# A graph-attention layer on one core: adding the target's score and the mask on POOL, and leaving DVE the rest of the softmax

**Profiler page.** How to read it: one execution, slowest core, us unless ns; L and a number is a source line. 1 busy time by engine, 2 the same in 40 slices (tenths; PEclk the granted TensorE clock), 3 DMA queues, 4 the chain that set the end, 5 groups by cost and what they waited for, 6 DMA issues and landing times.

```text
span 1603.3 us, 49688 instructions
## 1 busy us (share of the span) xinstructions
PE 1359.4 (85%) x22245; PEld 992.1 (62%) x22245; DVE 1004.7 (63%) x1519; ACT 681.5 (43%) x1600; POOL 130.5 (8%) x102
## 2 busy tenths in 40 slices
PE   4969999996499999999997898838888886888885
PEld 3959988886244454454445898825656654566564
DVE  5389999999200010000114898888888887888874
ACT  3236666664110000001111000047777777777776
POOL 1511011100000000000000000021111110111000
PEclk9999999998799999999997999968999998899998
DMA  6628787756779699869971776400000000000000
GB/s 207 222 82 242 220 248 218 233 150 160 229 258 409 228 345 325 300 215 373 301 281 44 201 208 202 136 29 13 13 13 13 13 13 8 12 13 14 26 3 24
DMA packets 214641, 250.30 MB, mean 156 GB/s; under 512 B 43578, under 2 KB 146487, under 8 KB 214294
## 3 DMA queue, kind: packets, MB, share of 16 engines
q1 hardware_dynamic: 210422, 236.52, 45.5%
q0 software_dynamic: 4000, 10.54, 2.1%
HBM read 197.88 MB, written 49.14 MB: 154 GB/s over the span
## 4 chain that ended last, share of the span: by engine, by line
PE 44%; DVE 27%; DVEq 12%; DMA 7%; issue 4%; ACT 4%; SPq 1%; POOL 0%; ACTq 0%; POOLq 0%
PE bank L682 25%; DVE Lq L1351 7%; DVEq L1304 5%; PE bank L609 4%; DVE L L1166 4%; DVE Hx L1358 3%; PE bank L749 3%; DVE Hw L1176 3%; PE bank L719 2%; DVEq L1366 2%; PE bank L579 2%; DVEq L1171 2%; DMA hib<-slp 2%; PE bank L760 2%; DMA drow<-in_dst,rowi 2%
## 5 line engine op out<-in xcount | busy, mean ns | idle before, releaser
L1014 ACT COPY Att<-bank 128x400 f32<-128x400 f32 x800 | 336.7, 525 | 121.7 <-PE bank L749 120.0
L749 PE MATMUL bank<-Hx,Lq 64*128 64x100 f16 x6400 | 229.7, 218 | 96.6 <-DVE Hx L1358 91.0
L749 PEld LDWEIGHTS bank<-Hx,Lq 64*128 64x128 f16 x6400 | 170.6, 100 | 176.8 <-DVE Hx L1358 103.6
L760 PE MATMUL bank<-Att,xa 128*32 128x128 f32 x5000 | 222.2, 295 | 0.0
L609 PE MATMUL bank<-L,Hw 128*52 128x128 bf16 x4800 | 167.9, 225 | 35.6 <-DVE Hw L1176 27.4
L1358 DVE TENSOR_TENSOR Hx<-Hq,wdup 128x3328 f16<-128x3328 f16 x100 | 184.7, 1889 | 3.7
L609 PEld LDWEIGHTS bank<-L,Hw 128*52 128x52 bf16 x4800 | 144.7, 108 | 45.4 <-DVE Hw L1176 38.8
L894 ACT COPY rows<-bank 116x512 f32<-116x512 f32 x200 | 117.8, 589 | 119.3 <-PE bank L609 105.1
L719 PE MATMUL bank<-Tp,lob 128*128 128x100 bf16 x2418 | 152.9, 211 | 15.9 <-DVE sel L1290 13.7
L719 PEld LDWEIGHTS bank<-Tp,lob 128*128 128x128 bf16 x2418 | 148.3, 99 | 19.7 <-DVE sel L1290 11.3
L682 PE MATMUL bank<-pieces,xs 128*128 128x512 f32 (+1 forms) x350 | 137.2, 552 | 17.8 <-DMA pieces<-adj 17.8
(11 more groups left out here) (175 smaller groups left out, 1359.1 us busy)
## 6 DMA issues: line engine op xcount, KB each, us to landing
pieces<-adj SPq DMA_DIRECT2D x90, 1280.0 KB, 8.9
adj<-rows SPq DMA_DIRECT2D x100, 416.0 KB
lob<-slp SPq DMA_DIRECT2D x26, 992.0 KB, 6.3
ea<-in_edge_attr SPq DMA_DIRECT2D x25, 992.0 KB, 8.5
hib<-slp SPq DMA_DIRECT2D x78, 64.0 KB, 4.8
pieces<-adj SPq DMA_DIRECT2D x15, 320.0 KB, 3.1
lh_d<-dup SPq DMA_DIRECT2D x25, 64.0 KB, 4.3
lhd<-lh_d SPq DMA_DIRECT2D x25, 64.0 KB, 1.8
```

What stands on the lines that cost most here:

```text
L749: m = pe.matmul(bank[i % 3 * 2 + d][:, v * H * NB:(v + 1) * H * NB].rearrange("p (h i) -> p h i", h=H), Lq[n % 2][rows, pp, :], Hx[n % 2][ ...
L760: m = pe.matmul(bank[7][h * HD:(h + 1) * HD, 0:P], xa[:, i, h * HD:(h + 1) * HD], Att[j % 2][:, h * NB + i, :], start=(i == 0), stop=(i == ...
L1014: m = act.copy(o[:, d, :, :], bank[i % 3 * 2 + d][:, 0:4 * H * NB].rearrange("p (q i) -> p i q", q=4))
```

**Old kernel.**

| | us |
|---|---|
| median of 3 runs | 1601.72 (1601.37 to 1603.68) |
| profiled execution | 1605.02 |
| its span, first to last instruction | 1603.3 |
| PE busy | 1359.4 (85%) |
| DVE busy | 1004.7 (63%) |
| ACT busy | 681.5 (43%) |
| POOL busy | 130.5 (8%) |

**Task.**

```python
h = (node_features @ W_node.T).reshape(num_nodes, H, HD)
e = (edge_features @ W_edge.T).reshape(num_edges, H, HD)
att = jnp.sum(jnp.concatenate([h[src], h[tgt], e], axis=-1) * a, axis=-1)
att = jnp.where(att > 0, att, 0.2 * att)
m = jnp.maximum(segment_max(att, tgt), 0.0)
ex = jnp.exp(att - m[tgt])
denom = segment_sum(ex, tgt) + (num_edges - deg)[:, None] * jnp.exp(-m)
h_prime = segment_sum((ex / denom[tgt])[:, :, None] * h[src], tgt)
x = _layernorm(x + h_prime)
```

**Modification.** POOL gets a function of its own for each block: it multiplies the mask with 3e38 into a tile below, adds the target's score to the gathered scores (am), and adds below to that (lg, two buffers). It interleaves this with its gathers: gather j now stands behind the logits of block j - 2 on POOL's queue. DVE waits for lg and begins with the leaky step. The mask is thus added before the leaky step; a masked slot still has a value so low that its exponential is 0. Two semaphores are new (lg_step, lg_ready), and so are the tiles lg and below.

```diff
+            def logits_of(j):
+
+                pool.wait_ge(s[f"zr{j % 3}"], 16 * (j // 3 + 1))
+                if j:
+                    pool.wait_ge(s["lg_ready"], j)
+                pool.tensor_scalar(below[:, :], negb[:, j, :], GONE, None, ALU.mult)
+                pool.tensor_tensor(am[:, 0, :, :], zr[:, j % 3, :, :].rearrange("p u h -> p h u"),
+                                   sdst[:, j, :].rearrange("p (h o) -> p h o", o=1).broadcast_to([P, H, U]), ALU.add).then_inc(s["lg_step"], 1)
+                pool.wait_ge(s["lg_step"], j + 1)
+                if j >= 2:
+                    pool.wait_ge(s["s1_sb"], j - 1)
+                pool.tensor_tensor(lg[:, j % 2, :, :], am[:, 0, :, :], below[:, :].rearrange("p (o u) -> p o u", o=1).broadcast_to([P, H, U]),
+                                   ALU.add).then_inc(s["lg_ready"], 1)
+
             def attention():
                 pool.wait_ge(s["z_out"], 16 * (NH + 1))
-                for j in range(NB):
+                for j in range(NB + 2):
+                    if j >= 2:
+                        logits_of(j - 2)
+                    if j >= NB:
+                        continue
                     if j >= 3:
-                        pool.wait_ge(s["s1_sb"], j - 2)
+                        pool.wait_ge(s["lg_step"], j - 2)
                     pool.indirect_dma_start(out=zr[:, j % 3, :, :].rearrange("p u f -> p (u f)"), out_offset=None, in_=z_d,
...
             def logits_of(j):
                 v = j % 2
-                dve.wait_ge(s[f"zr{j % 3}"], 16 * (j // 3 + 1))
+                dve.wait_ge(s["lg_ready"], j + 1)
                 if j >= 2:
                     dve.wait_ge(s["e_sb"], j - 1)
-                dve.tensor_tensor(am[:, 0, :, :], zr[:, j % 3, :, :].rearrange("p u h -> p h u"),
-                                  sdst[:, j, :].rearrange("p (h o) -> p h o", o=1).broadcast_to([P, H, U]), ALU.add)
-                dve.drain()
-                dve.scalar_tensor_tensor(out=am[:, 1, :, :], in0=am[:, 0, :, :], scalar=0.2, in1=am[:, 0, :, :], op0=ALU.mult, op1=ALU.max)
-                dve.drain()
-                dve.scalar_tensor_tensor(out=am[:, 0, :, :], in0=negb[:, j, :].rearrange("p (o u) -> p o u", o=1).broadcast_to([P, H, U]),
-                                         scalar=GONE, in1=am[:, 1, :, :], op0=ALU.mult, op1=ALU.add)
-                dve.drain()
-                dve.tensor_reduce(mx[:, 0, :], am[:, 0, :, :], AX.X, ALU.max)
-                dve.drain()
-                dve.tensor_tensor(am2[:, v, :, :], am[:, 0, :, :],
+                dve.scalar_tensor_tensor(out=am[:, 1, :, :], in0=lg[:, v, :, :], scalar=0.2, in1=lg[:, v, :, :], op0=ALU.mult, op1=ALU.max)
+                dve.drain()
+                dve.tensor_reduce(mx[:, 0, :], am[:, 1, :, :], AX.X, ALU.max)
+                dve.drain()
+                dve.tensor_tensor(am2[:, v, :, :], am[:, 1, :, :],
                                   mx[:, 0, :].rearrange("p (h o) -> p h o", o=1).broadcast_to([P, H, U]), ALU.subtract)
```

More of the change, by code:

```diff
@@ L172, in build @@
             zr = sb("zr", [P, 3, U, H], F32, c)
-            am = sb("am", [P, 2, H, U], F32, c)
+            am, lg = sb("am", [P, 2, H, U], F32, c), sb("lg", [P, 2, H, U], F32, c)
+            below = sb("below", [P, U], F32, c)
             am2, ex = sb("am2", [P, 2, H, U], F32, c), sb("ex", [P, 2, H, U], F32, c)
@@ L191, in build @@
             bc0 bc1 bc2 bc3 bh0 bh1 bh2 bh3 lt_ready p4_ps p4_sb  z_ready z_out z_pad pad_out
-            zr0 zr1 zr2 lhd0 lhd1 lhd2 s1_sb e_sb zhi_sb zlo_sb q_ps wdup_sb hx_ready set_ps set_sb pr_ps oT_sb t_ps fin_sb y_sb outs scale_sb
+            zr0 zr1 zr2 lhd0 lhd1 lhd2 lg_step lg_ready s1_sb e_sb zhi_sb zlo_sb q_ps wdup_sb hx_ready set_ps set_sb pr_ps oT_sb t_ps fin_sb y_sb outs scale_sb
             g_init g_ld g_zeroed g_x0 g_keys g_bc g_in0 g_in1 g_in2 g_in3 g_in4 g_armed g_msgs g_arg g_ex g_tot g_news g_out
```

**Estimate beforehand.** DVE's logits were taken to bound the attention cycle: 27.1 us removed from DVE, less 12.6 for stops of Hx and 1.0 at the start, is 13.5 us off, giving 1588.2 us, range 1579 to 1606.

**Outcome.** The edit saved 1.0% of the run time.

| | before | changed |
|---|---|---|
| median of the runs | 1602.7 us (1601.4 to 1604.1) | 1587.3 us (1584.6 to 1590.5) |
| ratio | | 0.990 (95%: 0.988 to 0.992) |
| profiled execution | 1605.0 us | 1589.9 us |
| its span | 1603.3 us | 1588.1 us |

The kernel became 1.0% faster: 15.4 us by the medians, 15.2 us between the two profiled executions. The range of the ratio leaves out 1, and the runs of the two kernels do not overlap.

What follows compares the result with a forecast made beforehand.

Steps and rivals of the forecast that it cites:

- The bound and the cycle: Attention stage: DVE's logits are on the path in all 23 cycles of 20.2 us; removing two steps saves 1.18 us each.
- POOL's adds: Two 128x256 adds per block on POOL, each taken as 0.60 us, within 0.49 to 1.20 us.
- The price x: Odd half's Hx after Lq: DVE waits for POOL's lg add, 0.60 us (0 to 1.20) in 21 cycles, 12.6 us.
- the sign that I had set: Gap between odd Lq and its Hx: 0.08 us plus x expected; staying at 0.08 us would mean the first rival holds.
- The PE limit: PE's wait before the odd half, 0.69 us in 17 cycles, caps DVE's saving; said not to bite at 0.58 us.
- my forecast case: x from 0.3 to 0.95 us on the odd half's Hx: 1585.5 to 1596 us, chance 0.52.
- the first rival: PE takes over: POOL waits, DVE never (x = 0), PE's wait caps the gain; 17.8 us off, 1583.9 us, chance 0.22.
- PE's wait before the odd half: PE before the odd half's Hx: its wait was to be 0.1 us where it was 0.69.
- The start: First blocks of attention: DVE's leaky step comes late behind POOL's gathers and adds; loss 1.0 us, at most 2.5 us.
- below and am in the cover: POOL's below and am run beside finish and weights_of, where DVE waits 0.99 us for wdup; costed at nothing.
- The sum: Whole kernel: 27.1 - 12.6 - 1.0 = 13.5 us off, giving 1588.2 us.
- The slower rival: Between Lq and the odd half's first Hx: lg add holds Hx longer than it saves; 1612.8 us at x = 1.7, chance 0.16.

Runs made afterwards that it cites:

- e1: The kernel before without the target's score and the mask anywhere, POOL only gathering: 1580.8 us, ratio 0.984.
- e4: The kernel before with only the target's score added on POOL, right behind the gather, and the mask kept on DVE: 1601.9 us, ratio 1.000.
- e2: The kernel before with all its DVE steps, plus POOL's three operations whose results nobody reads: 1615.3 us, ratio 1.007.
- e3: The changed kernel with POOL's second add (lg) made twice in a row: 1608.3 us, ratio 1.003.
- e10: e4 with POOL's one add also waiting until DVE has finished both Hx of the odd half: 1588.6 us, ratio 0.992.

**Why the prediction was right, point by point.**

**The bound and the cycle.** Right for the kernel before. DVE's logits were on its path, and taking 1.20 us from them (1.18 forecast) took 0.78 us from the plain cycle.

**POOL's adds.** Forecast 0.60 us each within 0.49 to 1.20, measured 0.70 to 0.72 without company. From the figure for 2048 columns in the Trainium skill, page GPSIMD Engine Reference, section 3.1, an estimate for 256 columns is 0.56 us; the trace has 0.72.

**The price x.** The mechanism was right and the size off: 0.38 us against 0.60, with 0 to 1.20 as bounds. I took x as the length of the add. But Hx is drawn out by only half of it. It also showed otherwise than I wrote: I looked for it in the gap between Lq and Hx, which stayed at 0.08 us; it lies in Hx's own duration. By the sign that I had set, a gap of 0.08 us meant that POOL alone is kept waiting, and the sign was wrong. On the Trainium skill, page SBUF — State Buffer, section Who interferes with whom: that a reading POOL instruction and a two-input DVE operation exclude each other holds here in both directions; that the second is blocked for the whole of the other does not show in full, with 0.38 us lost to an add of 0.72.

**The PE limit.** I wrote that it does not bite, as 0.58 us is under PE's 0.69. With x at 0.38 it was 1.20 - 0.38 = 0.82, and it did bite, though little: PE waits in only 9 of 23 odd halves, the cycles at full clock are 0.82 us shorter and those at 0.91 are 0.73 to 0.80, and two are 20.6 and 20.7 us. So the changed kernel stands between my forecast case and the first rival. What I had wrong is the cap as one number. I read 0.69 us from cycles in which the granted clock was 0.92. It moves with the clock: in e1 a cycle at 1.00 gave back all 1.19 us, one at 0.91 gave 0.75 to 0.82, and one at 0.85 lost 0.4 us in spite of the shorter logits. The prediction brought in the clock only for the lower end of its range. That PE's wait before the odd half would be 0.1 us did not come either: it is 0.8 us in most of the nine and none in the other 14.

**The start.** The term that was missed most: 1.0 us forecast with 2.5 as the upper bound, 4.5 measured. The late lg was counted fairly (leaky at 1.3 us late, forecast 1.0, though the terms as I wrote them add to 1047.5 us, 0.8 late, and not to 1047.7). What the sum left out is that POOL does the work of four blocks there in a row and stops DVE's short dependent steps nine times, each by 0.2 to 0.9 us.

**below and am in the cover.** Right: L1380 was drawn out by 0.51 us and DVE's wait for wdup shrank from 0.99 to 0.51 us in the plain cycle. It held by the order of POOL's list: in e4 the same kind of add without below ahead of it fell between the Hx. I had argued it from the gather alone, which e4 shows to be too little.

**The sum.** 27.1 - 12.6 - 1.0 = 13.5 us forecast. Measured: 20.1 us gained from block 2 to the end, 4.5 us lost at the start, 0.4 us by the later begin of the stage, 15.2 us in all. The long part was some 5.6 us better than forecast (20.1 against 27.1 - 12.6 = 14.5) and the start 3.5 us worse (4.5 against 1.0): two errors that went against each other. The forecast of 1588.2 us against 1587.3 is better than its terms: that it came within 1 us is luck.

**The slower rival** was refuted by x. e2 shows its mechanism at its true price: the plain cycle is 0.36 us longer where DVE is the bound. POOL's work that brings nothing makes the kernel 0.7% slower, about half of it at the start.

What stays open: why an add of 0.72 us stops Hx by 0.38, one of the same length with a strided input by 0.56 (e4) and the second lg by 0.53 (e3). The two adds of e3 have the same shapes and patterns, so a strided input is not needed for the higher price; whether it adds to it was not told apart. Open too is what sets TensorE's clock in a given cycle, and with it how much of a saving on DVE is had.

**What to carry to other kernels.**

When work is moved from DVE to POOL, ask for each POOL instruction under which DVE operation it is issued and which stands next: it takes its turn there, and in e4 against e10 this alone was worth 13 us of 1600. What the second engine takes back is hidden only in idle time of the first, so a later edit that fills this idle time also makes the move worth less (15 us, then 8). How far a saving reaches before the next engine takes over is not one number either: in e1 it was all 1.19 us in cycles at full TensorE clock and 0.75 to 0.82 in cycles at 0.91, so read the clock of the cycle from which you take the other engine's room. And before moving work at all, look at what the idle time waits for: a wait that stands ahead of two instructions that do not need it was worth 28 us here, more than the change.

**What the runs showed of the hardware.**

- A POOL add issued under a two-input DVE operation ran at the next boundary between two DVE operations, even when DVE issues them back to back (e3, e4: 0.53 and 0.56 us on the second Hx).
- The stop shows as a longer DVE duration (4.07 us for two Hx in place of 3.69), not as a gap before it, which stayed at 0.08 us.
- One-input steps can be stopped too: the 4-column L1327, begun 0.2 us into an add, took 0.67 us in place of 0.16 at the start. A reduction was not: in e2 the one at 1049.98 us kept its 0.42 us, all of it inside an add of 0.80 us.
- The same set of 16 matmuls takes 0.54 us at TensorE's full clock and 0.85 us in a stretch at the lower one; in e1 this made cycles of 19.03, 19.42 and 20.58 us, at granted clocks of 1.00, 0.91 and 0.85.
